# Relative attention on eight cores: shifted score rows read back from memory 64 at a time instead of 128, with a smaller row pitch

## The chip, the cores and the metric

The kernel is one program that runs on all 8 cores of one Trainium2 chip. Each core works on one of the four sequences of 512 tokens (two cores share a sequence, and each writes its own half of the rows at the end). The cores don't talk to each other. The metric is device microseconds (us) of the slowest core for one execution.

## The reference, cut to what matters

The whole model is four layers (feed-forward, attention, feed-forward, each with a residual). The change touches only the attention of layer 0, which has 16 heads of 8 features and a relative shift of its position scores:

```
xn = layernorm(x) * ln_g + ln_b
q, k, v = heads(xn @ Wq + bq), heads(xn @ Wk + bk), heads(xn @ Wv + bv)
p = heads(pe @ Wp)                                   # 512 sinusoidal positions
content = einsum('bihd,bjhd->bhij', q + u_bias, k)
pos = einsum('bihd,jhd->bhij', q + v_bias, p)
padded = concatenate([zeros(B, H, S, 1), pos], -1).reshape(B, H, S + 1, S)
pos = padded[:, :, 1:].reshape(B, H, S, S)           # the relative shift
attn = softmax((content + pos) * dh ** -0.5)
out = einsum('bhij,bjhd->bihd', attn, v) @ Wo + bo
```

Row i of the shifted scores holds, for columns n up to i, the unshifted row i at column S - 1 - i + n; at column i + 1 it holds zero; and from column i + 2 on it holds the unshifted row i + 1 at column n - i - 2.

## The kernel before, in words

Each layer is a block in which every engine runs a list of stages in order (`layer`, L2480). Layer 0 is a feed-forward stage, `RelativeAttention` (L1456) and a feed-forward stage. Four features give the picture of `RelativeAttention`:

**Steps.** The 16 heads are taken as 4 groups of 4 lanes, and the 512 query rows as TB = 4 tiles of P = 128. A step is one group and one tile, so there are 16 steps, each of 4 score tiles of 128 x 512. Group and tile of step r are r // 4 and q = r % 4.

**The shift through memory.** The skew by one column a row is done by the address arithmetic of DMAs. For each step TensorE computes the unshifted position scores of the 4 lanes (`positions`, L1659) into two PSUM banks in turn; ScalarE and VectorE copy them in turn into the buffer `pb` (`copy_positions`, L1644, with the copies in L1657 and L1655). `pb` holds two steps, so the copies of step w wait until the write of step w - 2 has landed. SyncE's queue, which issues all DMAs, writes the step to the memory tensor `shift` (`write`, L1525, with the DMA in L1534: 128 rows x 4 lanes x 2048 bytes). In memory the rows of a lane lie PITCH = 704 floats apart; the 192 floats behind the 512 scores of each row are zeros, written once at the start by 8 DMAs (L1518) from the zeroed buffer `blank`. Two steps later in its order, SyncE reads the step back with a row step of PITCH - 1, which is the skew (`shift`, L1541). It needs three DMAs: the first (L1558) reads columns 0 to `edge` = (q + 1) * 128 from the row itself, the second (L1559) reads the 128 columns of the diagonal block from the row below into a separate buffer `pu`, and the third (L1561) reads the columns right of `edge` from the row below straight into `ps`. In the diagonal block each of the two reads is zero where the other has the value, since both run into the zeros behind a row. The last tile has no third read, so there are 3, 3, 3 and 2 DMAs a step, 44 in all.

**Joining.** GpSimd adds the 128 x (4 x 128) block of `pu` onto the diagonal block of `ps` (`join`, L1563, the add in L1570), two steps ahead of use. `ps` and `pu` have AHEAD = 4 slots, so the reads of step r wait until VectorE has used step r - 4 (`after(... least ...)` in `shift`).

**The attention core.** `LaneCore` (L1163) runs 64 score tiles: TensorE makes the content scores (L1225), VectorE adds `ps` and finds the row minimum (L1238), ScalarE takes the exponential (L1250), VectorE inverts the sum (L1260), GpSimd scales (L1215), TensorE transposes (L1280; with a filler product on unused data ahead of each, L158), ScalarE and VectorE copy (L1292, L1294), TensorE multiplies with v (L1312). A step's four tiles go in chunks of two. The position copies for step i + 7 (EARLY = 7) stand in the same lists as step i of the core: behind each tile's instructions, ScalarE and VectorE do one of those copies, in order. So a copy that waits for a write to land holds up the core's own work on that engine. The first 7 steps of positions are done ahead of the core.

The order of SyncE's queue is: tails, then for w = 0 to 17, write w (waits for the copies of step w, and from step 8 on for the reads that still use the memory half), then the reads of step w - 2 (wait for the writes they read, and for the slot). All are on one DMA queue that feeds the 16 DMA engines.

GpSimd's list for the stage begins with `memset` of `v` and of `blank` (L1574, L1575), after which the semaphore `zero` releases SyncE's tails; then come the layer norm's power (L218), the first two joins, and the core.

Of the kernel before, what the change touches and what calls it, by code (L numbers as in the profile page):

```python
# [16 lines left out]
P = 128  # L17
B = 4
S = 512
TB = S // P  # L20
# [3 lines left out]
HALF = 2  # L24
# [40 lines left out]
def after(eng, sem, value):  # L65

    if value > 0:
        eng.wait_ge(sem, value)
# [114 lines left out]
class Norm:  # L183
# [31 lines left out]
    def pool(self, eng):  # L215
        m, nt = self.m, self.tiles
        eng.wait_ge(m.ln_var, self.n + 1)
        eng.tensor_tensor(m.rstd[:, 0:nt], m.var[:, 0:nt], m.mhalf[:, 0:nt], ALU.pow).then_inc(m.ln_rstd, 1)  # L218
# [1237 lines left out]
class RelativeAttention:  # L1456
# [3 lines left out]
    AHEAD = 4  # L1460
    EARLY = 7
    FACTOR = -8.0 ** -0.5
    PITCH = 704
    HIGHS = 4
    PARTS_READ = (3, 3, 3, 2)
    P_BANKS, Q_BANKS, K_BANKS, V_BANK = (0, 1, 3, 5), (2, 0), (4, 1), 3

    def __init__(self, m):
# [4 lines left out]

        lanes, gap = Stack.LANES, self.PITCH - S
        shared, self.pe_t, self.v, shifted, self.pu, self.pb, pt, ot, self.blank = m.carve(
# [23 lines left out]
            arrived=lambda step: (s.joined, step + 1))  # L1499
        self.scratch = m.nc.dram_tensor("shift", (2, lanes, (S + 1) * self.PITCH), F32).ap()  # L1500

# [3 lines left out]
    def rows(self, w):  # L1505

        flat_rows = self.scratch[w // TB % 2][:, 0:S * self.PITCH]
        return flat_rows.rearrange("l (i n) -> i l n", n=self.PITCH)

    def sync(self, eng):  # L1510
        s = self.s
        eng.wait_ge(s.zero, 1)
        gap = self.PITCH - S
        empty = self.blank.unsqueeze(1).to_broadcast([P, TB, gap])
        for half in range(2):
            for lane in range(Stack.LANES):
                tails = self.rows(half * TB)[:, lane, S:self.PITCH]
                eng.dma_start(tails.rearrange("(q p) n -> p q n", p=P), empty).then_inc(s.tails, 16)  # L1518
# [17 lines left out]
    def landed(self, r):  # L1536

        return self.read[r % self.AHEAD], 16 * sum(self.PARTS_READ[x % TB] for x in range(r % self.AHEAD, r + 1,
                                                                                          self.AHEAD))

    def shift(self, eng, r):  # L1541

        if r == 0:
            eng.wait_ge(self.s.tails, 16 * 2 * Stack.LANES)
        last = r if r % TB == TB - 1 else r + 1
        for w in range(r, last + 1):
            eng.wait_ge(self.wrote[w % 2], 16 * (w // 2 + 1))

        after(eng, self.core.s.least, (r - self.AHEAD + 1) * Stack.LANES)
        q, a, lean, done = r % TB, r % self.AHEAD, self.PITCH - 1, self.read[r % self.AHEAD]  # L1550
        mine, edge = q * P, (q + 1) * P

        def skewed(row, column, width):
            at = lean * row + column
            rows = self.scratch[r // TB % 2][:, at:at + P * lean]
            return rows.rearrange("l (p n) -> p l n", n=lean)[:, :, 0:width]

        eng.dma_start(self.ps[:, a, :, 0:edge], skewed(mine, S - 1, edge)).then_inc(done, 16)  # L1558
        eng.dma_start(self.pu[:, a], skewed(mine + 1, mine - 1, P)).then_inc(done, 16)  # L1559
        if edge < S:  # L1560
            eng.dma_start(self.ps[:, a, :, edge:S], skewed(mine + 1, edge - 1, S - edge)).then_inc(done, 16)  # L1561

    def join(self, eng, r):  # L1563

# [7 lines left out]
    def pool(self, eng):  # L1572
        s = self.s
        eng.memset(self.v, 0.0)  # L1574
        eng.memset(self.blank, 0.0).then_inc(s.zero, 1)  # L1575
        self.norm.pool(eng)
        for r in range(2):
            self.join(eng, r)
        self.core.pool(eng, lambda step: self.join(eng, step + 2))
# [423 lines left out]
class LinearAttention:  # L2003
# [127 lines left out]
    def sum(self, eng, ch, g):  # L2131
        s, sums, rc = self.s, self.soft[:, self.PARTS + g, :], self.soft[:, 2 * self.PARTS + g, :]
        eng.wait_ge(s.exp, g + 1)
        ch.link(eng.tensor_reduce(sums, self.groups(g), AX.X, ALU.add))
        eng.reciprocal(rc, sums).then_inc(s.inverse, 1)
# [344 lines left out]
def layer(m, n, stages, consts, out):  # L2480
# [4 lines left out]
    with m.nc.Block() as block:  # L2485
# [18 lines left out]
        @block.gpsimd  # L2504
        def _(pool):
            if consts:
                consts.pool(pool)
            else:
                pool.wait_ge(m.cleared, n)
            for st in stages:  # L2510
                st.pool(pool)
# [189 lines left out]
```

## Time and profile before

| | us |
|---|---|
| median of the 2 runs shown (889.01 and 900.99) | 895.0 |
| the profiled execution, its own time | 888.45 |
| its span, first to last instruction of the slowest core (core 2) | 886.6 |
| spans of the eight cores | 875.3 to 886.6 |

What lies around the span is 888.45 - 886.6 = 1.85 us. Times of rows are us from the span's start unless marked ns. All rows below are of core 2 (the slowest). Layer 0's attention ends near 190 us. "Idle before, releaser" tells what ended an engine's wait. SPq is SyncE's DMA queue; the duration of a DMA row there is the time that issuing it took SyncE, not the transfer.

### The profile page before, as it was taken

The numbers are of one execution on the slowest core, as the hardware profiler recorded it, in microseconds if no ns is written. First come the engines' busy times: TensorE is split into PE (matmuls) and PEld (weight loads), VectorE is DVE, ScalarE is ACT, GpSimd is POOL, SyncE is SP. The second block draws the span as 40 slices with busy tenths as digits, with TensorE's granted clock in tenths as the row PEclk, the third lists the DMA queues.
The fourth block names the chain that finished last, engine by engine and source line by source line (L and its number), as shares of the span: only waits on it lengthen the run. The fifth ranks groups of instructions, "written<-read, shape, count | busy, mean of one in ns | idle before, by whom it ended". The sixth has DMA issues, their size and how long they took to land. (4 is left out here: it accounts for less than half of the span.)

```text
span 886.6 us, 14332 instructions; the slowest of 8 cores (875.3 to 886.6 us)
## 1 busy us (share of the span) xinstructions
PE 766.9 (87%) x4727; PEld 548.2 (62%) x4727; DVE 551.8 (62%) x1494; ACT 441.6 (50%) x991; POOL 328.7 (37%) x395
## 2 busy tenths in 40 slices
PE   4848789886998989996988999976899979978978
PEld 2324556665885346675875676665677558835767
DVE  4446667653544877654446588575778667637844
ACT  2436667633761056645747674362866232137732
POOL 1004455622322734452316963151887000004500
PEclk9666989997999999997999999999999989968989
DMA  8289999604103300004105130101421022000011
GB/s 279 94 212 300 310 311 311 180 1 146 48 1 104 122 1 2 1 2 145 49 1 187 38 88 1 43 2 50 138 70 56 0 74 72 21 0 2 1 33 31
DMA packets 57835, 78.23 MB, mean 88 GB/s; under 512 B 5649, under 2 KB 42017, under 8 KB 57506
## 3 DMA queue, kind: packets, MB, share of 16 engines
q1 hardware_dynamic: 57762, 77.31, 28.8%
q8 instruction: 39, 0.64, 0.3%
q14 instruction: 34, 0.28, 0.1%
HBM read 57.25 MB, written 20.05 MB: 87 GB/s over the span
## 5 line engine op out<-in xcount | busy, mean ns | idle before, releaser
L75 PE MATMUL bank<-parts 128*128 128x512 f32 (+1 forms) x346 | 144.1, 416 | 21.7 <-ACT arena L607 9.3
L1215 POOL TENSOR_SCALAR arena<-arena,small 128x512 f32<-128x512 f32 (+3 forms) x160 | 100.5, 629 | 130.3 <-DVE small L1260 129.7
L1250 ACT ACTIVATE arena<-arena,small 128x512 f32<-128x512 f32 (+3 forms) x160 | 104.3, 653 | 86.6 <-DVE small L1238 85.5
L79 PE MATMUL bank<-parts 128*128 128x512 f32 (+1 forms) x346 | 135.9, 393 | 0.0
L76 PE MATMUL bank<-parts 128*128 128x512 f32 (+1 forms) x346 | 135.9, 393 | 0.0
L158 PE MATMUL bank<-idle 128*128 128x512 f32 x284 | 101.1, 461 | 7.2 <-POOLq L2550 6.9
L75 PEld LDWEIGHTS bank<-parts 128*128 128x128 f32 x346 | 67.9, 196 | 49.3 <-issue 18.5
L1280 PE MATMUL bank<-mats,arena 128*128 128x128 f32 x544 | 88.1, 290 | 10.3 <-POOL arena L1215 8.9
L1238 DVE CUSTOM_DVE_ANT_0 arena<-bank,arena 128x512 f32<-128x512 f32 (+3 forms) x128 | 74.2, 581 | 18.3 <-PE bank L1225 17.1
L1280 PEld LDWEIGHTS bank<-mats,arena 128*128 128x128 f32 x544 | 67.6, 147 | 28.4 <-POOL arena L1215 15.2
L218 POOL TENSOR_TENSOR rstd<-var,mhalf 128x4 f32<-128x4 f32 (+1 forms) x15 | 14.6, 972 | 181.8 <-DVE var L202 181.8
L79 PEld LDWEIGHTS bank<-parts 128*128 128x128 f32 x346 | 68.1, 197 | 14.5 <-DVE parts L689 0.7
L158 PEld LDWEIGHTS bank<-idle 128*128 128x128 f32 x284 | 57.7, 206 | 28.6 <-issue 8.0
L76 PEld LDWEIGHTS bank<-parts 128*128 128x128 f32 x346 | 68.4, 198 | 10.9 <-issue 1.0
L893 POOL TENSOR_TENSOR parts<-arena,parts 128x256 fp32r<-128x256 f32 x68 | 53.4, 788 | 31.1 <-ACT parts L885 31.1
L466 POOL TENSOR_TENSOR parts<-arena,parts 128x256 fp32r<-128x256 f32 (+1 forms) x32 | 35.0, 1106 | 75.6 <-ACT parts L459 75.4
L1134 ACT ACTIVATE arena<-bank 128x512 f32<-128x512 f32 x68 | 40.8, 601 | 39.3 <-PE bank L79 39.3
L607 ACT ACTIVATE arena<-bank,arena 128x512 f32<-128x512 f32 x64 | 42.4, 677 | 25.8 <-PE bank L79 25.6
L1312 PE MATMUL bank<-arena 128*32 128x128 f32 (+1 forms) x1088 | 51.7, 286 | 0.0
L1294 DVE COPY arena<-bank 128x512 f32<-128x512 f32 (+2 forms) x80 | 45.0, 579 | 10.2 <-PE bank L1280 9.6
L1292 ACT ACTIVATE arena<-bank 128x512 f32<-128x512 f32 (+1 forms) x80 | 41.8, 542 | 15.3 <-PE bank L1280 15.0
L1312 PEld LDWEIGHTS bank<-arena 128*32 128x32 f32 (+1 forms) x1088 | 37.7, 121 | 18.7 <-issue 13.5
(327 smaller groups left out, 1448.5 us busy)
## 6 DMA issues: line engine op xcount, KB each, us to landing
shift<-arena SPq DMA_DIRECT2D x16, 1024.0 KB, 11.3
arena<-in_l_w SPq DMA_DIRECT2D x68, 192.0 KB, 4.1
arena<-in_l_w SPq DMA_DIRECT2D x12, 514.0 KB, 6.9
arena<-shift SPq DMA_DIRECT2D x24, 256.0 KB, 9.4
arena<-shift SPq DMA_DIRECT2D x8, 768.0 KB, 10.3
arena<-shift SPq DMA_DIRECT2D x8, 512.0 KB, 10.5
arena<-shift SPq DMA_DIRECT2D x4, 1024.0 KB, 11.1
arena<-in_l_w SPq DMA_DIRECT2D x9, 384.0 KB, 3.2
```

The lines of the kernel that those rows point to most:

```text
L75: pe.matmul(out, wh, xh, start=start, stop=False)
L76: pe.matmul(out, wl, xh, start=False, stop=False)
L79: return pe.matmul(out, wh, xl, start=False, stop=stop)
L158: pe.matmul(bank[:, :], self.idle[:, 0:P], self.idle[:, :], start=True, stop=True)
L607: eng.activation(h[:, slot, :], m.bank[2 * which + j][:, :], ACT.Gelu, bias=self.ring[e % self.SLOTS][:, c:c + 1]).then_inc(done, 1)
L893: eng.tensor_tensor(self.wl[:, k, :], self.both(p), self.wh[:, k, :].bitcast(F32), ALU.subtract).then_inc(self.s.w_split, 1)
L1215: eng.tensor_scalar(sc, sc, self.at(self.rc, i), 1.0, ALU.mult, ALU.mult).then_inc(s.scaled, 1)
L1238: eng.tensor_tensor_reduce(self.slot(self.sc, i), self.banks[i % len(self.banks)][:, 0:self.width(i)], self.extra(n, q), self.factor(n), 3 ...
L1250: eng.activation(sc, sc, ACT.Exp, scale=-1.0, bias=self.at(self.stats, i), accum_out=self.at(self.sums, i)).then_inc(s.exp, 1)
L1280: last = eng.transpose(bank[:, k * P:k * P + P], sc[:, k * P:k * P + P], self.m.mat("ident"))
L1294: eng.tensor_copy(dst, src).then_inc(s.copied_dve, 1)
L1312: ins = eng.matmul(self.bank_of(j)[self.rows(n), q * P:q * P + P], self.v(n, k), pt[:, k * P:k * P + P], start=first and k == 0, stop=last ...
```

## The change

The reads of a step are made in two halves of 64 rows each. Each half has its own `edge`, 64 columns beyond its first row, so the read into `pu` is 64 columns wide and only fills two 64 x 64 blocks on the diagonal of each 128 x 128 block. The other two blocks of `pu` are zeroed once by GpSimd, and the join is as before. In the last tile the first half has a third read and the second has none, so there are 6, 6, 6 and 5 DMAs a step, 92 in all. A diagonal block of 64 runs at most 64 columns past the end of a row, and the pitch goes from 704 to 592 floats (80 zeros behind a row).

```diff
-    PITCH = 704
+    PITCH = 592
+    HALF = P // 2
     HIGHS = 4
-    PARTS_READ = (3, 3, 3, 2)
+    PARTS_READ = (6, 6, 6, 5)
...
         q, a, lean, done = r % TB, r % self.AHEAD, self.PITCH - 1, self.read[r % self.AHEAD]
-        mine, edge = q * P, (q + 1) * P
-
-        def skewed(row, column, width):
-            at = lean * row + column
-            rows = self.scratch[r // TB % 2][:, at:at + P * lean]
-            return rows.rearrange("l (p n) -> p l n", n=lean)[:, :, 0:width]
-
-        eng.dma_start(self.ps[:, a, :, 0:edge], skewed(mine, S - 1, edge)).then_inc(done, 16)
-        eng.dma_start(self.pu[:, a], skewed(mine + 1, mine - 1, P)).then_inc(done, 16)
-        if edge < S:
-            eng.dma_start(self.ps[:, a, :, edge:S], skewed(mine + 1, edge - 1, S - edge)).then_inc(done, 16)
+        for half in range(2):
+            mine = q * P + half * self.HALF
+            edge, to = mine + self.HALF, slice(half * self.HALF, half * self.HALF + self.HALF)
+
+            def skewed(row, column, width):
+                at = lean * row + column
+                rows = self.scratch[r // TB % 2][:, at:at + self.HALF * lean]
+                return rows.rearrange("l (p n) -> p l n", n=lean)[:, :, 0:width]
+
+            eng.dma_start(self.ps[to, a, :, 0:edge], skewed(mine, S - 1, edge)).then_inc(done, 16)
+            eng.dma_start(self.pu[to, a, :, to], skewed(mine + 1, mine - 1, self.HALF)).then_inc(done, 16)
+            if edge < S:
+                eng.dma_start(self.ps[to, a, :, edge:S], skewed(mine + 1, edge - 1, S - edge)).then_inc(done, 16)
...
         eng.memset(self.v, 0.0)
+        eng.memset(self.pu, 0.0)
         eng.memset(self.blank, 0.0).then_inc(s.zero, 1)
```

## Rows read from the trace of the kernel before

**Rows 1.** The page: span, then DMA share and GB/s in 40 slices.

```profile
span 886.6 us, 14332 instructions; the slowest of 8 cores (875.3 to 886.6 us)
...
DMA  8289999604103300004105130101421022000011
GB/s 279 94 212 300 310 311 311 180 1 146 48 1 104 122 1 2 1 2 145 49 1 187 38 88 1 43 2 50 138 70 56 0 74 72 21 0 2 1 33 31
```

**Rows 2.** Windows: start and end, sum, busy us (count) of each engine, clock, DMA share, GB/s.

```profile
core 2: us, PE busy (x) PEld busy (x) DVE busy (x) ACT busy (x) POOL busy (x), PEclk, DMA share, GB/s
38.00:48.00 10.00, 7.04 (x13) 2.68 (x13) 4.74 (x7) 5.58 (x12) 0.00 (x0) 0.67 0.54 210
48.00:74.00 26.00, 14.63 (x26) 5.62 (x26) 9.90 (x15) 8.74 (x14) 2.53 (x2) 0.57 0.96 262
74.00:146.00 72.00, 60.19 (x515) 40.55 (x515) 51.00 (x155) 47.97 (x114) 37.28 (x47) 0.86 1.01 303
146.00:170.00 24.00, 20.57 (x194) 14.07 (x192) 16.48 (x52) 16.37 (x39) 14.34 (x18) 0.93 1.00 296
170.00:190.00 20.00, 18.80 (x248) 14.50 (x247) 12.56 (x39) 11.20 (x26) 9.80 (x14) 1.00 0.02 5
```

**Rows 3.** Waits from 30 to 200 us: who for whom, total us, times, longest.

```profile
POOL arena L1570 <- DMA arena<-shift: 47.4, 5, 37.0
ACT arena L1657 <- DMA shift<-arena: 18.3, 8, 7.3
...
DVE arena L1655 <- DMA shift<-arena: 14.5, 7, 5.9
```

**Rows 4.** Joins (L1570) on GpSimd's timeline, 140 to 176 us.

```profile
142.96 1.28 POOL L1570 TENSOR_TENSOR arena<-arena 128x512 f32<-128x512 f32 x1
...
148.88 1.28 POOL L1570 TENSOR_TENSOR arena<-arena 128x512 f32<-128x512 f32 x1
...
162.76 1.26 POOL L1570 TENSOR_TENSOR arena<-arena 128x512 f32<-128x512 f32 x1 [2.42 <-DMA arena<-shift]
...
169.01 1.27 POOL L1570 TENSOR_TENSOR arena<-arena 128x512 f32<-128x512 f32 x1 [0.91 <-DMA arena<-shift]
...
174.58 1.28 POOL L1570 TENSOR_TENSOR arena<-arena 128x512 f32<-128x512 f32 x1
```

**Rows 5.** SyncE's timeline: writes 6, 13, 15; first read of step 13.

```profile
74.20 1.37 SPq L1534 DMA_DIRECT2D shift<-arena  x1
...
132.47 1.74 SPq L1534 DMA_DIRECT2D shift<-arena  x1
...
146.90 1.00 SPq L1534 DMA_DIRECT2D shift<-arena  x1
150.66 0.36 SPq L1558 DMA_DIRECT2D arena<-shift  x1
```

**Rows 6.** DMA traffic from 38 to 48 us: packets, MB; the queue's share.

```profile
DMA packets 1056, 2.10 MB, mean 210 GB/s; under 512 B 32, under 2 KB 32, under 8 KB 1056
## 3 DMA queue, kind: packets, MB, share of 16 engines
q1 hardware_dynamic: 1056, 2.10, 54.4%
```

**Rows 7.** The same from 16 to 20 us.

```profile
DMA packets 1977, 1.47 MB, mean 368 GB/s; under 512 B 61, under 2 KB 1977, under 8 KB 1977
...
q1 hardware_dynamic: 1977, 1.47, 109.6%
```

**Rows 8.** The same from 74 to 146 us.

```profile
q1 hardware_dynamic: 18057, 21.75, 100.9%
```

**Rows 9.** DMA issues by line: ns min/median/max to issue, first and last start.

```profile
L1534 SPq DMA_DIRECT2D shift<-arena x16: 359/664/2651, 37.9 to 146.9; - x16
L1558 SPq DMA_DIRECT2D arena<-shift x16: 359/360/2061, 48.5 to 159.8; - x16
L1559 SPq DMA_DIRECT2D arena<-shift x16: 663/1210/3817, 49.0 to 161.0; - x16
L1561 SPq DMA_DIRECT2D arena<-shift x12: 1041/2133/3570, 50.1 to 158.6; - x12
```

**Rows 10.** GpSimd's and VectorE's timelines at the start; position copies by VectorE.

```profile
6.20 1.80 POOL L1574 MEMSET arena<- 128x2048 f32 x1
7.94 0.26 POOL L1575 MEMSET arena<- 128x192 f32 x1
...
12.06 0.88 DVE L325 TENSOR_SCALAR arena<-arena,small 128x512 f32<-128x512 f32 x2 [2.53 <-ACT arena L252]
...
L1655 DVE COPY arena<-bank x32: 672/692/694, 35.5 to 146.0; 128x512 f32<-128x512 f32 x32
```

## The prediction

> **What bounds the kernel now.** I read the page first. Its DMA line has one long stretch of 9s, slices 3 to 7 of 40, about 44 to 177 us, and outside it DMA is mostly idle [rows 1]. The `shift` traffic lies in that stretch. The windows come next [rows 2]: the share of the 16 DMA engines is 0.96 from 48 to 74 us, 1.01 from 74 to 146 and 1.00 from 146 to 170, and 0.02 after that. No compute engine is that full in any of them: TensorE is busy 60.19 of 72.00 us in the long one, and that includes filler products. Then the waits, to see whether the full DMA engines hold somebody up [rows 3]. The position copies wait for a write to land 8 times on ScalarE (18.3 us) and 7 times on VectorE (14.5 us), and behind such a copy stand the core's own instructions. The join waits 5 times: 37.0 us of its 47.4 us is the first one, when GpSimd has nothing else to do.
>
> The pace shows it too. Between the issue of write 6 at 74.20 us and of write 15 at 146.90 us are 9 steps, 8.1 us each [rows 5]. When the last copy has been made (it starts at 146.0 us, [rows 10]), the joins follow each other in 5.9 us (142.96 to 148.88) and in 5.6 us (169.01 to 174.58) [rows 4]. So the core alone could go at 5.6 to 5.9 us a step, and the DMA engines make it 8.1. Until write 13 has landed (issued at 132.47 us, [rows 5]), each us of DMA work is a us of the stage. Ahead of write 13 in the queue stand the reads of steps 0 to 10, eleven of them. After that the core has seven or so steps left, which the DMA engines mostly keep up with: the joins of steps 13 and 14 still wait 2.42 and 0.91 us for their reads, that of step 15 doesn't [rows 4].
>
> **The price of a step's transfers now.** A write is 512 packets of 2048 bytes. From 38 to 48 us nothing but writes ran: 54.4% of 16 engines over 10 us is 87.0 us of engine time for 1024 such packets (and 32 small ones), so 85 ns each, 2.72 us a write, 386 GB/s while the engines are busy [rows 6]. From 16 to 20 us only 768-byte packets ran: 1.096 x 16 x 4 us = 70.1 us for 1977 packets, 36 ns each with the small ones [rows 7]. The line through these two is 6.8 ns a packet and 0.038 ns a byte. It gives 26 ns for 512 bytes, and an estimate of 17 ns for 256.
>
> A step reads 512 x 4 x (512 + 128) bytes = 1.31 MB. By that line, with the packet sizes of the four tiles, this is 3.7 us. What it really takes: from 74 to 146 us the engines moved 21.75 MB in 72.6 us of full use [rows 8]. Nine writes are 9.44 MB and 24.5 us; the other 12.3 MB are 9.4 steps of reads in 48.1 us, 5.1 us a step. So 1.4 us of a step's reads is stall, which I can't put down to anything in this trace.
>
> **The change part by part.**
>
> *Fewer bytes.* `pu` takes 64 columns instead of 128: 512 packets of 256 bytes for 512 of 512, 9.7 ns less each, over 16 engines 0.31 us a step. The splits of `edge` move bytes between the first and the third read, with the same number of packets, but in the last tile 256 packets are added: 256 x 6.8 / 16 = 0.11 us in one step of four. Three more DMAs a step (48 in all) each add one semaphore packet an engine, at 6.8 ns each 0.02 us a step. Together 0.26 us off a step of 3.7; with today's stalls in proportion (5.1 / 3.7) it is 0.36 us.
>
> *Reads that fill only 64 partitions at a time.* This is what decides the forecast. Now each read fills 128 partitions, with 16 engines that each have their own eight of them. In the new form all 16 engines work on rows 0 to 63 and then, in queue order, all 16 on rows 64 to 127. If an engine's way into its partitions is what gives 386 GB/s at 16 engines, and each half of the partitions has only half of these ways, then the reads have 193 GB/s at best. The trace of before has no transfer of this form, so I bound it. From below: the ways don't matter, and only the 0.36 us comes off. From above: every packet takes double, 2 x 3.44 us, with today's 1.4 us of stall on top, 8.3 us a step for 5.1. My value is the nearest row, the rate without stalls of [rows 6], halved: a step now reads 512 x 4 x (512 + 64) bytes = 1.18 MB, at 193 GB/s 6.1 us, with the stalls hidden under the slower pace, since an engine that stalls leaves the way to its neighbour. That is 1.0 us more a step.
>
> The Trainium skill, page "SBUF — State Buffer", section "Door 1: The DMA port swizzle", states such a rule: DMA bandwidth goes by how many of 16 ports the partitions reach, 0 to 63 and 64 to 127 reach 8 each, with 196 GB/s measured for 64 partitions and 328 for 128; two transfers to the two halves at once gained 6%. By its 196 the reads of a step would be 6.0 us, an estimate from that page; no run here shows it yet.
>
> On the path stand eleven steps of reads until write 13: 11 x 1.0 = +11 us. Behind them, reads 11 to 15 are slower too. The join of step 13, whose first read is issued at 150.66 us [rows 5], waits 2.42 us already, and reads 12 and 13 that come ahead of it cost 2 us more; the join of step 14 pays another 1. I take +3 us. Sum: +14 us.
>
> *SyncE's issue time.* A step now takes SyncE 0.66 + 0.36 + 1.21 + 2.13 = 4.4 us by medians [rows 9], and much of that is a full queue pushing back: the same kind of DMA takes 0.36 us when it comes first. Halves have half the packets. If a half costs half, nothing changes; at the least 0.36 us for each added one it is 1.1 us more, 5.5 us of an 8 us step. I take nothing. If every half costs as much as a whole, it is 8.1 us (a rival below).
>
> *Pitch 592.* The same bytes are written a step. The 8 tails shrink from 768-byte to 320-byte packets, 36 to 19 ns, 4096 x 17 / 16 = 4.4 us of engine time less. They run around 20 us, when nobody waits for the DMA engines, and the first read comes at 48.5 us [rows 9]: nothing. Whether rows 2368 bytes apart stall less or more than rows 2816 apart isn't shown; the bounds are today's stall gone and twice today's stall, 11 x 1.4 = 15 us either way. I take nothing.
>
> *The zeroing of `pu`.* 128 x 2048 on GpSimd, as `v`, 1.80 us [rows 10]. It delays `zero` from 8.2 to about 10 us, and with it the tails, which end long before the first read at 48.5. VectorE's next long instruction begins at 12.06 us. GpSimd's next task comes after 20 us. Nothing; uncovered it would be 1.8 us. The join is the same 1.28 us block.
>
> Sum against the profiled execution: 888.45 + 14 = 902.5 us. The median of the runs shown lies 6.5 us above that execution, and its lower run at it; the number that I give stays near the execution's scale, 903 us.
>
> **The rivals.**
>
> *Only the bytes count* (faster). The place is the same queue until write 13: 11 x -0.36 = -4 us, and about 1 us off the joins' waits at the end, 883.5 us. For it: the engines' own time explains the 3.7 us of a step without any shared way, and the 1.4 us of stall are something else. It decides if 16 engines can fill 64 partitions at over about 250 GB/s (1.18 MB in 4.7 us); two engines of a pair that have drifted a half apart in their queues would do it.
>
> *Small packets eat the saving.* A 256-byte packet costs what one of 512 costs: no 0.31 us, but 0.02 us a step for semaphores and 0.11 us in every fourth: under +1 us over eleven steps, 889 us. Against it: the line of two sizes has only 6.8 ns that don't go with the bytes. The Trainium skill, page "DMA: Bandwidth & Descriptors", section "Specifications", states a rule for it: transfers want 512 bytes for line rate, and do a read-modify-write below.
>
> *SyncE becomes the bound.* With 8.1 us of issuing a step and its waits for copies on top, a step would be 9.5 to 10 us for 8.1; over eleven steps +15 to +20, about 906 us. Against it: first DMAs of a step with 512 packets are issued in 0.36 us.
>
> *The pitch changes the stalls.* Gone: 888.45 - 5 - 15 = 868 us. Doubled, beside the slower halves: 902.5 + 15 = 917 us. Nothing in the trace speaks for either.
>
> **How the numbers follow.** Slower halves 0.48 (own range 893 to 916), only the bytes 0.24, small packets 0.08, SyncE 0.07, pitch better 0.05, pitch worse 0.08. A measurement of this kernel can tell about 2%, which is 18 us. Over 2% faster is left to the better pitch, 0.05. Over 2% slower: 0.3 of the slower halves, half of SyncE's case, most of the worse pitch: 0.25. The rest, 0.70, is within 2%. The range goes from 881, below the bytes-only case, to 920.
>
> **What the profile after would show.** DMA share still near 1 in the stage. Slower halves: fewer GB/s than 303 in the long window, about 2.2 MB a step in 8.8 us of work, 250; steps of about 9 us between writes; more than 33 us of waits of the copies for writes; the join's waits past 150 us longer. Only the bytes: GB/s as now, a step of 7.7 us. SyncE bound: DMA share clearly below 1 and SyncE issuing without a pause. The forecast is wrong if the GB/s of the stretch stay at 300 or above, or if the stage isn't longer.

## The result, and the profile after

| | before | after |
|---|---|---|
| median, us | 893.72 (18 runs, lowest 887.34) | 903.05 (19 runs, lowest 896.73) |
| profiled execution, its own time | 888.45 | 905.32 |
| its span, slowest core | 886.6 (core 2) | 903.4 (core 6) |
| attention of layer 0: start of its last addition (L1370), median of the eight cores | 187.5 | 196.5 |

The ratio is 1.0099, 95% interval 1.0069 to 1.0129: slower by 1%, about 9 us, and within the 2% to which the prediction gave 0.70. The loss is in the stage that was changed: its end comes 9.0 us later. The part behind it is the same program, and from profile to profile its median over the eight cores lay between 695 and 705 us. So where one stage is asked about, I give its end (L1370, median of the eight cores) beside the ratios. It is of one execution, the profiled one, and run 11 below, whose transfers have the sizes of before, ended at 188.2 us for 187.5: a microsecond or two of it says nothing. (The ratios leave out executions in which one die lagged at a lower clock or which lay over 1.5% above the fastest of the same kernel; the profiled executions of runs 3, 4 and 5 are among those left out, so of them only how long packets took is read.)

The windows of the kernel after answer to [rows 2]:

```profile
38.00:48.00 10.00, 7.38 (x13) 2.92 (x13) 4.61 (x8) 5.35 (x12) 0.00 (x0) 0.67 0.54 207
48.00:74.00 26.00, 12.69 (x21) 4.83 (x22) 8.84 (x13) 7.97 (x12) 2.54 (x2) 0.57 1.03 250
74.00:146.00 72.00, 56.68 (x461) 37.74 (x461) 47.61 (x141) 44.72 (x105) 33.95 (x43) 0.86 1.10 265
146.00:170.00 24.00, 19.50 (x195) 13.05 (x197) 16.77 (x52) 16.13 (x38) 12.62 (x16) 1.00 1.08 246
170.00:190.00 20.00, 16.86 (x162) 12.03 (x162) 11.80 (x39) 10.88 (x27) 11.26 (x14) 0.83 0.63 110
```

Where only writes run (38 to 48 us) nothing has changed. In the long window the rate falls from 303 to 265 GB/s while the share rises from 1.01 to 1.10, and the transfers now last into the window after 170 us. A share over 1 can only come of records of packets that overlap, since each counts its packet's whole time. TensorE does 461 products for 515, as its steps take longer.

The waits from 30 to 210 us answer to [rows 3]:

```profile
POOL arena L1573 <- DMA arena<-shift: 48.9, 5, 35.2
ACT arena L1661 <- DMA shift<-arena: 25.4, 10, 8.0
...
DVE arena L1659 <- DMA shift<-arena: 21.5, 10, 6.8
```

The position copies wait 46.9 us for writes to land, 32.8 before. The DMA queue in the long window ([rows 8] before):

```profile
q1 hardware_dynamic: 17630, 19.00, 108.9%
```

This gives the price of a packet: 1.089 x 16 x 72 us / 17630 = 71 ns for 1078 bytes in the mean, against 64 ns for 1204 bytes before. The line of the prediction, 6.8 ns and 0.038 ns a byte, gives 48 and 53 ns. So a packet costs 1.49 times its line where it cost 1.22 times (medians of the eight cores 1.46 and 1.21). This factor, a packet's mean time over its line, is used for the experiments too.

SyncE's queue: writes 6, 13 and 15, for [rows 5], and the issues by line, for [rows 9]:

```profile
76.94 1.19 SPq L1535 DMA_DIRECT2D shift<-arena  x1
...
138.00 0.50 SPq L1535 DMA_DIRECT2D shift<-arena  x1
...
154.47 1.25 SPq L1535 DMA_DIRECT2D shift<-arena  x1
```

```profile
L1561 SPq DMA_DIRECT2D arena<-shift x32: 573/634/2714, 47.4 to 173.0; - x32
L1562 SPq DMA_DIRECT2D arena<-shift x32: 610/662/1432, 48.2 to 173.7; - x32
L1564 SPq DMA_DIRECT2D arena<-shift x28: 617/644/2035, 49.6 to 172.1; - x28
L1535 SPq DMA_DIRECT2D shift<-arena x16: 359/536/1301, 36.9 to 154.5; - x16
```

A step takes 77.5 / 9 = 8.6 us for 8.1. SyncE issues for 2 x (0.63 + 0.66) + 1.75 x 0.64 + 0.54 = 4.2 us of it and isn't the bound. A read of 64 rows is never issued in less than 0.57 us, though, where a first one of 128 rows took 0.36. The joins of steps 12 to 15 on GpSimd, for [rows 4]:

```profile
163.47 1.28 POOL L1573 TENSOR_TENSOR arena<-arena 128x512 f32<-128x512 f32 x1 [2.11 <-DMA arena<-shift]
...
172.01 1.26 POOL L1573 TENSOR_TENSOR arena<-arena 128x512 f32<-128x512 f32 x1 [3.18 <-DMA arena<-shift]
...
178.67 1.28 POOL L1573 TENSOR_TENSOR arena<-arena 128x512 f32<-128x512 f32 x1
...
184.97 1.28 POOL L1573 TENSOR_TENSOR arena<-arena 128x512 f32<-128x512 f32 x1
```

And a place where I had expected nothing, the start, for [rows 10]: GpSimd's and VectorE's timelines after. Then VectorE's L209 of the kernel before, first at the same place and then at the start of the next stage, with GpSimd idle:

```profile
6.72 1.80 POOL L1577 MEMSET arena<- 128x2048 f32 x1
8.46 1.80 POOL L1578 MEMSET arena<- 128x2048 f32 x1
10.21 0.16 POOL L1579 MEMSET arena<- 128x80 f32 x1
...
6.80 4.22 DVE L209 TENSOR_SCALAR xn<-x,mv,rstd 128x128 f32<-128x128 f32 x4 [1.21 <-POOL rstd L218]
...
13.47 0.88 DVE L325 TENSOR_SCALAR arena<-arena,small 128x512 f32<-128x512 f32 x2 [2.19 <-ACT arena L252]
```

```profile
6.29 2.57 DVE L209 TENSOR_SCALAR xn<-x,mv,rstd 128x128 f32<-128x128 f32 x4 [1.21 <-POOL rstd L218]
...
193.22 1.12 DVE L209 TENSOR_SCALAR xn<-x,mv,rstd 128x128 f32<-128x128 f32 x4 [1.14 <-POOL rstd L218]
```

The four instructions of L209 take 1.12 us with GpSimd idle, 4.22 us beside the longer zeroing, on every core, and 2.57 us beside the shorter one of the kernel before. In the trace of core 6 the first two of the four take 3.65 and 3.45 us and end 0.08 and 0.15 us behind the last zeroing; the other two take 0.33 us each. Before, core 2, the first two take 1.99 and 1.80 us and again end just behind the last zeroing.

### The profile page after: what moved, and what is told of

The parts are those of the page before. It is cut to its first block and busy times, and to the rows that moved or that the text cites. A ratio compares the mean times of both kernels' runs of the same rounds, so it can differ in the third digit from the quotient of the medians.

```text
span 903.4 us, 14381 instructions; the slowest of 8 cores (884.2 to 903.4 us)
## 1 busy us (share of the span) xinstructions
PE 769.0 (85%) x4727; PEld 551.5 (61%) x4727; DVE 557.2 (62%) x1494; ACT 441.5 (49%) x991; POOL 329.1 (36%) x396
## 5 line engine op out<-in xcount | busy, mean ns | idle before, releaser
L75 PE MATMUL bank<-parts 128*128 128x512 f32 (+1 forms) x346 | 145.8, 422 | 24.3 <-ACT arena L607 8.8
L79 PE MATMUL bank<-parts 128*128 128x512 f32 (+1 forms) x346 | 138.2, 400 | 0.0
L76 PE MATMUL bank<-parts 128*128 128x512 f32 (+1 forms) x346 | 138.1, 399 | 0.0
L158 PE MATMUL bank<-idle 128*128 128x512 f32 x284 | 103.0, 468 | 7.2 <-POOLq L2554 6.9
L75 PEld LDWEIGHTS bank<-parts 128*128 128x128 f32 x346 | 69.7, 202 | 51.8 <-issue 21.0
L218 POOL TENSOR_TENSOR rstd<-var,mhalf 128x4 f32<-128x4 f32 (+1 forms) x15 | 14.6, 973 | 182.7 <-DVE var L202 182.7
L79 PEld LDWEIGHTS bank<-parts 128*128 128x128 f32 x346 | 69.4, 200 | 14.6 <-DVE parts L689 0.5
L76 PEld LDWEIGHTS bank<-parts 128*128 128x128 f32 x346 | 69.6, 201 | 11.5 <-issue 1.0
```

The source lines that it names most:

```text
L75: pe.matmul(out, wh, xh, start=start, stop=False)
L76: pe.matmul(out, wl, xh, start=False, stop=False)
L79: return pe.matmul(out, wh, xl, start=False, stop=stop)
L158: pe.matmul(bank[:, :], self.idle[:, 0:P], self.idle[:, :], start=True, stop=True)
```

## The experiments

**Theory A** is the one of the prediction: a DMA that fills 64 partitions, 0 to 63 or 64 to 127, has half of the ways into them, so that the 16 engines of a read would share them two and two. **Theory B**: the new pitch costs. **Theory C**: the number of DMAs costs, through SyncE or their semaphores.

**1. The halves at the old pitch.** The changed kernel with

```diff
-    PITCH = 592
+    PITCH = 704
```

> The changed kernel with its pitch put back to 704. Theory A (reads that fill only 64 partitions reach half of the ways into them): the halves are still there, so nearly the whole loss stays, ratio to before 1.007 to 1.012, and packets of 1024 bytes stay near 80 ns median where the kernel before had 46. Theory B (rows 2368 bytes apart stall writes and reads): the loss goes, ratio 1.00 or below since fewer bytes are read. A mixture shows in between: 2048-byte packets took 103 ns in the mean after for 93 before, which at 8192 written packets is up to 5 us of engine time.

Ratio 1.0134 (1.0100 to 1.0168), end of the stage 193.0. The loss stays, so the new pitch isn't its cause. The factor of a packet is 1.38 (core 3), and packets of 1024 bytes took 54 to 82 ns (medians of the eight cores), as theory A wants on six of the cores. The stage ends 3.5 us before that of the changed kernel, though, and in that kernel 2048-byte writes took 89 to 91 ns in the long window for 84 here. The ratio went the other way, so whether the pitch adds something beside the halves stays open.

**2. Halves alone.** The kernel before, with

```diff
+        for part in range(2):
+            to = slice(part * P // 2, (part + 1) * P // 2)
...
-        eng.dma_start(self.ps[:, a, :, 0:edge], skewed(mine, S - 1, edge)).then_inc(done, 16)
+            eng.dma_start(self.ps[to, a, :, 0:edge], skewed(mine, S - 1, edge)[to]).then_inc(done, 16)
```

and the same for the other two reads (PARTS_READ 6, 6, 6, 4).

> The kernel before, pitch 704 and all its bytes, with each read split into rows 0 to 63 and rows 64 to 127 (22 DMAs for 11). Theory A: slower than the changed kernel, since the reads of a step are 1.31 MB and not 1.18 MB at the halved rate: 1.0 to 1.7 us more a step over eleven steps and 3 us behind them, +14 to +22 us, ratio 1.016 to 1.025. Theory C (what costs is the number of DMAs: SyncE's issue time and the semaphore packets): the same ratio as the even and odd split and the lane split, all near 1.01. Theory B (pitch): 1.00.

Ratio 1.0226 (1.0188 to 1.0265), end of the stage 201.9, 14.4 us later.

**3. Even and odd rows.** The same with `to = slice(part, P, 2)`.

> As the low and high split, but one DMA takes the 64 even rows and the other the 64 odd rows: the same number of DMAs, packets and bytes, and each DMA now spans all 128 partitions. Theory A: no loss against before, ratio 0.998 to 1.004, and packets back at the times of before (512 bytes 27 ns, 1024 bytes 46 ns median). Theory C: the ratio of the low and high split.

Ratio 1.0038 (1.0003 to 1.0074). It stands for two groups: of twelve executions four took 894.04 to 896.76 us and seven 903.88 to 908.53, where 22 of the 23 of the kernel before took 893.61 to 901.47. Why isn't known. So the price in this run is anything up to 1%, still apart from run 2, whose executions took 911.07 to 920.98.

**4. Lanes.** The same with two lanes of all rows in each DMA, `self.ps[:, a, to, ...]` and `to = slice(part * 2, part * 2 + 2)`.

> The kernel before with each read split by lanes, two lanes of all 128 rows in each DMA: again 22 DMAs for 11. Theory A: ratio 0.998 to 1.004. Theory C: the ratio of the low and high split. If this and the even and odd split are both a little slower than 1, that part is the price of the number of DMAs.

Ratio 1.0041 (1.0012 to 1.0070).

Runs 2 to 4 have the same number of DMAs, the same bytes and packets and, in 2 and 3, 64 rows in each DMA. They differ in which partitions one DMA fills. The DMA queue from 74 to 146 us, for 2, 3 and 4 in this order (cores 1, 2 and 0):

```profile
q1 hardware_dynamic: 17041, 19.63, 107.7%
```

```profile
q1 hardware_dynamic: 17322, 20.27, 99.5%
```

```profile
q1 hardware_dynamic: 18637, 22.07, 99.4%
```

Low and high rows: 73 ns a packet for 1152 bytes, 1.44 times the line. Even and odd: 66 ns, 1.29 times; lanes: 61 ns, 1.19 times, and no share over 1. The median times of packets of one size are plainer still. From 74 to 146 us one of 1024 bytes took 46 ns on every core in the kernel before and in runs 3 and 4, but 56 to 82 in run 2 and 76 to 82 in the changed kernel; one of 512 bytes 27 ns against 32 to 47 and 42 to 51. Theory A is shown: 2.3% for low and high, 0.4% by the ratios for the others. That 0.4% is what is left for theory C, some 3.5 us for 44 more DMAs, 0.08 us each, or up to 1% by the upper group of run 3; by which way it comes isn't settled.

**5. The new pitch alone.** The kernel before with `PITCH = 592`.

> The kernel before with nothing changed but the pitch, 592 for 704. The zeros behind a row are then too few for reads 128 columns wide, so in the diagonal blocks some sums hold scores of a neighbouring row where a zero belongs; the transfers and all other work are the same in number and size. Theory A (half of the ways): all reads fill 128 partitions, ratio 0.997 to 1.004. Theory B (the new pitch costs): 1.006 to 1.012. A better pitch would be below 0.997.

Ratio 1.0032 (0.9998 to 1.0067). No effect of 592 for 704 stands out, and the ratio of run 1, where 704 was the slower, has the other sign.

**6. The fewer bytes without the halves.** The two large reads are cut at the middle of the diagonal block, the same column for all 128 rows. Then only the 64 x 64 blocks are missing: the row below for the upper, the row itself for the lower half. The fourth argument of `skewed` is the number of rows. `PITCH` is 592, `PARTS_READ` 4, 4, 4, 4, and `pu` is zeroed once.

```diff
+        mid = mine + P // 2
+        eng.dma_start(self.ps[:, a, :, 0:mid], skewed(mine, S - 1, mid)).then_inc(done, 16)
+        eng.dma_start(self.pu[0:P // 2, a, :, 0:P // 2], skewed(mine + 1, mine - 1, P // 2, P // 2)).then_inc(done, 16)
+        eng.dma_start(self.pu[P // 2:P, a, :, P // 2:P], skewed(mine + P // 2, S - 1 + mid, P // 2, P // 2)).then_inc(done, 16)
+        eng.dma_start(self.ps[:, a, :, mid:S], skewed(mine + 1, mid - 1, S - mid)).then_inc(done, 16)
```

> The bytes of the changed kernel, but the two large reads of a step fill all 128 partitions again (columns up to the middle of the diagonal block from the row itself, the rest from the row below); only the two 64 x 64 blocks for pu, 0.13 of 1.18 MB, are read in two halves. Pitch 592, 4 DMAs a step for 6. Theory A: the loss is gone, 11 times -0.2 us, and 20 more DMAs than before at the 0.08 us that the even and odd and the lane split put on one (0.4% for 44 DMAs) give +1.7 us: ratio 0.995 to 1.002. If the loss came with the 256-byte packets or the pitch, the ratio stays at 1.006 to 1.012.

Ratio 0.9991 (0.9962 to 1.0020), end of the stage 183.0, 4.5 us before that of the kernel before; in the whole time no gain is seen. In the long window, core 0:

```profile
q1 hardware_dynamic: 20714, 21.44, 103.0%
```

57 ns a packet for 1035 bytes, 1.24 times the line: as before the change, with the small packets in.

**7. One DMA for `pu`, at pitch 577.** As 6, with `pu` packed to 64 columns and filled by one DMA over 128 partitions, which a row step of 576 allows (PARTS_READ 3, 3, 3, 3), and not zeroed; the join becomes two of 64 partitions.

> As the one with full reads, and pu in one DMA over 128 partitions too: at a pitch of 577 the row below of the upper 64 and the row itself of the lower 64 lie on one regular stride. 3 DMAs a step, packed pu, two joins of 64 partitions. Theory A: 11 times -0.36 us, ratio 0.993 to 0.999. The rows then begin at multiples of 2308 bytes instead of 2816; if writes to such rows cost more, writes take over 95 ns median for 84 and the ratio is above 1.00.

Ratio 1.0280 (1.0229 to 1.0331), end of the stage 210.0. My expectation of a gain was wrong, and the second branch of it holds. From 38 to 48 us, where only writes run:

```profile
q1 hardware_dynamic: 1047, 2.08, 97.8%
```

0.978 x 160 us / 1047 = 149 ns a packet; 0.544 x 160 / 1056 = 82 before.

**8. Halves in turn.** The changed kernel with its six reads in another order: first reads of both halves, `pu` reads of both, last reads of both.

```diff
-        for half in range(2):
...
+        for kind in range(3):
+            for half in range(2):
...
```

> The changed kernel with its six reads in another order: first reads of both halves, then the pu reads of both, then the last reads of both, instead of all of the low half and then all of the high half. Same transfers. Theory A with engines that run in step: nothing changes, ratio 1.007 to 1.013. Theory A with engines that drift apart by a transfer: two engines that share a way are then more often in different halves, and part of the loss goes, 1.002 to 1.007.

Ratio 1.0022 (0.9994 to 1.0049), end of the stage 190.8: 5.7 us of the 9.0 come back by order alone, on the same transfers. So theory C can't carry the loss: these are the same 92 DMAs, and the kernel is 0.2% slower than before, not 1%. In the long window, core 6 of both:

```profile
q1 hardware_dynamic: 18347, 19.23, 105.1%
```

The factor of a packet is 1.42 there for 1.49, in the median of the eight cores 1.37 for 1.46. Packets of 1024 bytes took 54 to 71 ns, where the changed kernel had 76 to 82, those of 512 bytes 31 to 35 for 42 to 51: part of the loss comes back in the packets themselves. That an engine works on the low half while its partner is at the high one would explain it, but is only argued.

**9. No reads into `pu`.** The kernel before without the read in L1559 (`pu` zeroed once; PARTS_READ 2, 2, 2, 1).

> The kernel before without the reads into pu (pu is zeroed once, the joins stay): the diagonal blocks lack the row below. It prices DMA work: 512 packets of 512 bytes less a step, 36 ns each in the mean, 1.15 us over 16 engines. If each us of DMA work until write 13 is a us of the stage, eleven steps give -12.7 us, ratio 0.984 to 0.988, unless the core's own pace of 5.6 to 6.2 us a step comes first. If only about half of it is passed on, as with the halves (9 us measured for 14), -6 us, ratio 0.992 to 0.995.

Ratio 0.9832 (0.9786 to 0.9878), end of the stage 173.2, 14.3 us earlier. Write 13 is issued at 117.7 us for 127.7 (medians of the eight cores): of the 12.7 us of DMA work that eleven steps lose, 10.0 have come by then, beside a `pu` zeroing that takes some back. The other 4.3 come behind write 13. So DMA work is passed on nearly in full until write 13, and still in part after it.

**10 and 11. Where rows begin.** The kernel before with `PITCH = 705`, and with `PITCH = 712`.

> The kernel before with rows 705 floats apart, 2820 bytes, so that only every sixteenth row begins at a multiple of 64 bytes; all else is as before. If the row starts were what made writes take 149 ns a packet in the run with pitch 577 (85 ns before), writes take about that here too: 512 x 64 / 16 = 2.0 us more a step, thirteen writes, +20 to +30 us, ratio 1.022 to 1.034. If it was the packed pu with its two joins, or the pu read over all 128 partitions, the ratio is within 0.997 to 1.004.

> The kernel before with rows 712 floats apart, 2848 bytes, every second row at a multiple of 64 bytes and the others 32 bytes beside one. If a start at a multiple of 32 bytes is as good, ratio 0.997 to 1.004 and writes at 84 ns median. If it has to be 64, half of the rows pay: ratio 1.010 to 1.018 and a mean near 117 ns.

The DMA queue from 38 to 48 us, for 705 (core 5) and 712 (core 3):

```profile
q1 hardware_dynamic: 998, 1.89, 99.5%
```

```profile
q1 hardware_dynamic: 1037, 2.06, 53.9%
```

At 2820 bytes the ratio is 1.0293 (1.0240 to 1.0346) and a written packet takes 160 ns. At 2848 bytes it is 0.9980 (0.9938 to 1.0022), and 83 ns. So it was the row starts that spoiled run 7. With every second start at an odd multiple of 32 bytes writes are as fast as before; with seven of eight starts off the multiples of 32 bytes, as at both 2820 and 2308, the mean is nearly double.

**12. Full reads at the old pitch.** Run 6 with `PITCH = 704`.

> The kernel with full reads of both large parts and only pu in halves (ratio 0.9991 at pitch 592), with the pitch of before, 704. If the pitch plays no part, as the run with 592 alone says, the ratio is again 0.996 to 1.002. The sum by the price of pu packets (1.15 us a step for 512 packets of 512 bytes gave -15 us): 256 bytes less a packet save at most 0.3 us a step, -3 us, 0.9965, and 5 more DMAs in four steps take back 1 to 2 us.

Ratio 0.9828 (0.9755 to 0.9900), more than any term of mine explains. It rests on three executions of the kernel before, 899.74, 902.70 and 908.36 us; the median of all eleven was 908.36, and beside the other runs it was 893.72 to 901.20. The end of the stage is 182.7, as in run 6. I take from it that full reads are not slower than before and end the stage 4.8 us earlier. How much of the 1.7% is the kernel stays open.

## Why the prediction came out as it did

*What bounds the kernel.* Right: run 9 takes DMA work away, and the stage ends 14.3 us earlier for an expected 12.7. But 4.3 of them come behind write 13, so that write is no sharp end of the path. Two readings were loose and carry nothing: the stretch from 44 to 177 us is slices 3 to 8, and the joins 5.9 us apart (142.96 to 148.88) begin before the last copy is made.

*Halves of the partitions.* The mechanism was right and is shown by runs 2 to 4. Its size was not quite. The Trainium skill, page "SBUF — State Buffer", section "Door 1: The DMA port swizzle", says that DMA bandwidth goes by how many of 16 ports the partitions reach, and that 0 to 63 reach 8. Runs 2 and 3 agree: only which partitions a DMA fills differs between them, and a 1024-byte packet took 56 to 82 ns in the one and 46 in the other. I had 1.0 us a step and eleven steps, +11 us by write 13. On the median of the eight cores write 13 is issued at 127.7 us before and 135.7 after, +8.0, so 0.7 a step. Less than that is the halves' own, since the extra DMAs and the zeroing are in it. I had put all reads at half the rate, about 250 GB/s in the long window; it was 265.

*The joins behind write 13.* I had +3 us, and the size came out nearly right: core by core, from write 13 to the end of the stage it is 58.3 us before and 60.8 after in the mean of the eight, +2.5; the joins of steps 12 and 13 waited 2.11 and 3.18 us and that of step 14 not at all, where before the three waited 0.34, 2.42 and 0.91. That is 1.6 us more of waits on the slowest cores, not 3, and one step earlier than I had it. (In means, which add up as medians don't, write 13 comes 7.9 us later and the end 10.4.)

*Fewer bytes.* -0.36 us a step and -5 us in all; runs 6 and 12, which have this without the halves, end the stage 4.5 and 4.8 us earlier. In the stage this fits, but the ratios don't bear it out: run 6's allows a gain of 3.4 us at most, and run 12's shows more than bytes explain. Small packets don't eat the saving: in both runs one of 256 bytes took 18 ns in the median on every core, for my 17, where one of 512 bytes took 27 before.

*Zeroing `pu`: this step failed.* I had put it at nothing, because GpSimd had no other task and VectorE's next long instruction came after it. But VectorE was in the middle of L209 beside it. That grew from 2.57 to 4.22 us, and L325 followed 6.67 us behind the start of L209, for 5.01 us before in the median of the cores (5.77 on core 2). The first write is issued at 36.5 us in the six kernels with this zeroing and at 35.3 in the eight without, means over all cores; so about 1 us reaches the writes, and how much of it the stage pays isn't shown apart. The Trainium skill, page "SBUF — State Buffer", section "Who interferes with whom", says that VectorE and GpSimd share a pair of ports, that `tensor_scalar` can take it in a mode that uses both ports, and that then the one who comes second is blocked for the other's whole instruction. The trace agrees: two instructions of L209 that began beside the zeroing ended only 0.08 and 0.15 us behind the last of its three instructions, and L209 with GpSimd idle takes 1.12 us.

*SyncE's issue time.* Not the bound, but not nothing: 0.4% for 44 more DMAs in runs 3 and 4, so part of the 9 us may be this. It was a second term at nothing that isn't nothing.

*Pitch.* 592 for 704 shows no effect in runs 5, 6 and 12, as taken; beside the halves it is open (run 1). That a pitch can cost 26 us wasn't in my bounds, which came from stalls of today.

The sum was +14 us, a ratio of 1.016; measured is 1.0099. That 903 and 903.05 agree so closely is luck, two misses that cancel: the loss was 5 us too large, and the profiled execution, from which I counted, lies 5 us below the median of before. The term that was too large is the halves', and it was so by more than 3 us, since two terms that I had at nothing, the zeroing and the number of DMAs, are in the measured loss.

## What to carry to other kernels

Where DMA engines are the bound, count not only bytes but which partitions each DMA fills: reads split into low and high partitions cost 2.3%, the same reads split into even and odd rows 0.4%, at most 1%. To save bytes in a skewed read, cut columns, not rows: that cost nothing here, and ended the stage 4.5 us earlier. And look at where rows begin in memory: where only writes ran, a 2048-byte packet took 82 to 83 ns at pitches of 2816, 2848 and 2368 bytes, and 149 to 160 at 2820 and 2308. A zeroing on an idle GpSimd isn't free when VectorE is at work beside it.

## What I had not expected of the hardware

- The order of the same six reads was worth 5.7 us of the stage.
- Writes with most row starts off the multiples of 32 bytes took nearly double (runs 7 and 10).
- Four VectorE instructions of 1.12 us took 4.22 us beside GpSimd's zeroing.
- A read of 64 partitions takes SyncE at least 0.57 us to issue, one of 128 with twice the packets 0.36 us when it comes first.
